# Reordering the load stage of a fused four-layer image kernel and moving the mode-weight split into it

## What was changed

In each step `row_sums` goes ahead of `rest_rows`; `high_rows` moves from the end of a step to an early place of the next one, `band_copy` goes one step later, and `analyse` goes behind both block transposes. A half is loaded by two transfers instead of six (a wrapped edge adds one). For image 0 alone there are four tile buffers instead of two, and the transposes and the analysis have PSUM banks of their own for each parity. The split of the mode weights, eight parts, is done inside image 0's load stage, a part every four halves, with one buffer instead of two; tiles are fetched as soon as the constants have been issued. Two constants are staged at other addresses of `SCR`.

```diff
-        T = [SCR[:, 1408 * u:1408 * (u + 1)].rearrange("p (j r c) -> p j r c", j=2, c=C) for u in range(2)]
+        T = [at.rearrange("p (j r c) -> p j r c", j=2, c=C)
+             for at in (SCR[:, 0:1408], SCR[:, 1408:2816], R1[:, 2048:3456], R1[:, 6144:7552])]
         ta = [SCR[:, 2816 + 1024 * u:3328 + 1024 * u].rearrange("p (j k c) -> p j k c", j=2, c=C) for u in range(2)]
...
         idy = SCR[:, 1280:1408]
-        WM = [R1[:, 2048 * u:2048 * (u + 1)].rearrange("p (n o) -> p n o", o=C) for u in range(2)]
-        W16 = [R1[:, 4096 + 2048 * u:6144 + 2048 * u].bitcast(F16).rearrange(
-            "p (n s o) -> p n s o", s=2, o=C) for u in range(2)]
+        WM = R1[:, 0:2048].rearrange("p (n o) -> p n o", o=C)
+        W16 = R1[:, 4096:6144].bitcast(F16).rearrange("p (n s o) -> p n s o", s=2, o=C)
         WB = [(R1[:, 2048 * i:2048 * (i + 1)] if i < 4 else SCR[:, 2048 * (i - 4):2048 * (i - 3)]).bitcast(F16).rearrange(
...
         o_rows = out.rearrange("b h (p j) c -> b p h (j c)", j=2)
-        c32 = SCR[:, 512:768].rearrange("p (k c) -> p k c", c=C)
-        cv32 = SCR[:, 1024:1792].rearrange("p (k n) -> p k n", n=P)
+        c32 = SCR[:, 6656:6912].rearrange("p (k c) -> p k c", c=C)
+        cv32 = SCR[:, 6912:7680].rearrange("p (k n) -> p k n", n=P)
         CONSTS = [(id32[:], ident), (grp[:], group), (fld[:], fold), (wan[:], w_analysis), (wsy[:], w_synthesis),
...
             return (b * 4 + layer) * NST
+        def columns(a, s):
+            return bank(4 if isinstance(a, int) and s % 2 else 7)[:, 256 * (s % 2):256 * (s % 2) + 256]
+        def turned(a, m):
+            return bank(5 + m) if isinstance(a, int) else bank(6)
+        def slot(a, s):
+            return s % 4 if isinstance(a, int) else s % 2
+        def tile_count(a, s):
+            if isinstance(a, int):
+                return 32 * (s // 4 + (8, 9, 1, 1 + s // 31)[s % 4])
+            return 544 * a + 32 * (s // 2 + s // 31)
         def past(eng):
...
                 sp.sem_inc(s_out[u], 16)
+                sp.sem_inc(s_tile[u], 192 + 64 * u)
             for dst, src in CONSTS:
                 sp.dma_start(dst, src).then_inc(s_const, 16)
-            sp.wait_ge(s_const, 16 * len(CONSTS))
-            sp.wait_ge(s_prep, 10)
-            for j in range(8):
-                u = j % 2
-                if j >= 2:
-                    sp.wait_ge(s_wl, j - 1)
-                sp.dma_start(WM[u], modes[:, 32 * j:32 * j + 32, :]).then_inc(s_wm[u], 16)
-                if j:
-                    sp.wait_ge(s_wl, j)
-                    sp.dma_start(halves[j - 1], W16[1 - u].rearrange("p n s o -> p (n s o)")).then_inc(s_ws[1 - u], 16)
-            sp.wait_ge(s_wl, 8)
-            sp.dma_start(halves[7], W16[1].rearrange("p n s o -> p (n s o)")).then_inc(s_ws[1], 16)
-            for u in range(2):
-                sp.wait_ge(s_ws[u], 64)
             def load(a, s):
-                u = s % 2
-                if s >= 2:
-                    sp.wait_ge(s_tp, a * 64 + 2 * s - 2)
+                u = slot(a, s)
+                back = s - (4 if isinstance(a, int) else 2)
+                if back >= 0:
+                    sp.wait_ge(s_tp, a * 64 + 2 * back + 2)
                     past(sp)
-                    sp.wait_ge(s_s1, a * HALVES + s - 1)
+                    sp.wait_ge(s_s1, a * HALVES + back + 1)
                     past(sp)
+                first, last = 8 * s - 2, 8 * s + 9
+                lo, hi = max(first, 0), min(last, W)
                 for j in range(2):
                     src = x_cols[a, j]
-                    sp.dma_start(T[u][:, j, 2:10, :], src[:, 8 * s:8 * s + 8, :]).then_inc(s_tile[u], 16)
-                    above, below = (8 * s + 254) % 256, (8 * s + 8) % 256
-                    sp.dma_start(T[u][:, j, 0:2, :], src[:, above:above + 2, :]).then_inc(s_tile[u], 16)
-                    sp.dma_start(T[u][:, j, 10:11, :], src[:, below:below + 1, :]).then_inc(s_tile[u], 16)
+                    sp.dma_start(T[u][:, j, lo - first:hi - first, :], src[:, lo:hi, :]).then_inc(s_tile[u], 16)
+                    if lo > first:
+                        sp.dma_start(T[u][:, j, 0:lo - first, :], src[:, W + first:W, :]).then_inc(s_tile[u], 16)
+                    if hi < last:
+                        sp.dma_start(T[u][:, j, hi - first:11, :], src[:, 0:last - W, :]).then_inc(s_tile[u], 16)
             def band_store(a, c):
...
             def halves_of(a, b):
+                lead = 1 if b is not None else 3
                 if a is not None:
-                    load(a, 0)
-                    load(a, 1)
+                    for s in range(lead + 1):
+                        load(a, s)
                 for h in range(AHEAD):
...
                         store(b, h - 1)
-                    if a is not None and 2 <= h + 1 < HALVES:
-                        load(a, h + 1)
+                    if a is not None and h and h + lead < HALVES:
+                        load(a, h + lead)
+                    if b is None and h % 4 == 0:
+                        if h:
+                            sp.wait_ge(s_wl, h // 4)
+                            sp.dma_start(halves[h // 4 - 1], W16.rearrange("p n s o -> p (n s o)")).then_inc(s_ws, 16)
+                        if h < HALVES:
+                            sp.dma_start(WM, modes[:, 8 * h:8 * h + 32, :]).then_inc(s_wm, 16)
                     if a is not None and h % 2 and h >= 5:
...
                         past(sp)
+                if b is None:
+                    sp.wait_ge(s_ws, 128)
                 if a is not None:
...
             def block_turn(a, s, m):
-                pe.wait_ge(s_tile[s % 2], 96 * (a * 16 + s // 2 + 1))
-                if s or m or not isinstance(a, int) or a:
+                pe.wait_ge(s_tile[slot(a, s)], tile_count(a, s))
+                if not isinstance(a, int):
                     pe.wait_ge(s_xin, a * 64 + 2 * s + m)
+                elif 2 * s + m >= 2:
+                    pe.wait_ge(s_xin, 2 * s + m - 1)
                 past(pe)
...
                         r = 2 + 2 * (2 * m + kk)
-                        t = pe.transpose(bank(6)[:, (2 * kk + j) * P:(2 * kk + j + 1) * P], T[s % 2][:, j, r:r + 2, :], id32[:])
+                        t = pe.transpose(turned(a, m)[:, (2 * kk + j) * P:(2 * kk + j + 1) * P], T[slot(a, s)][:, j, r:r + 2, :], id32[:])
                 t.then_inc(s_tp, 1)
...
                 pe.wait_ge(s_rl, a * HALVES + s + 1)
-                if s >= 2:
-                    pe.wait_ge(s_wb, a * HALVES + s - 1)
+                if not isinstance(a, int):
+                    pe.wait_ge(s_wb, a * HALVES + s)
+                elif s >= 2:
+                    pe.wait_ge(s_wb, s - 1)
                 past(pe)
...
                     for part, rows in enumerate((rows_hi, rows_lo)):
-                        t = pe.matmul(bank(7)[:, 256 * (s % 2):256 * (s % 2) + 256], wan[:, j, :], rows[s % 2][:, j, :],
+                        t = pe.matmul(columns(a, s), wan[:, j, :], rows[s % 2][:, j, :],
                                       start=j == 0 and part == 0, stop=j == 1 and part == 1)
...
                         turn(b, 2 * h - 1)
-                    if a is not None and 0 <= h - 2 < HALVES:
-                        analyse(a, h - 2)
                     if a is not None and 0 <= h - 1 < HALVES:
...
                         block_turn(a, h - 1, 1)
+                    if a is not None and 0 <= h - 2 < HALVES:
+                        analyse(a, h - 2)
             halves_of(0, None)
...
             act.wait_ge(s_const, 16 * len(CONSTS))
-            for j in range(8):
-                u = j % 2
-                act.wait_ge(s_wm[u], 16 * (j // 2 + 1))
-                if j >= 2:
-                    act.wait_ge(s_ws[u], 16 * (j // 2))
+            def mode_high(j):
+                act.wait_ge(s_wm, 16 * (j + 1))
+                if j:
+                    act.wait_ge(s_ws, 16 * j)
                     past(act)
-                act.activation(W16[u][:, :, 0, :], WM[u], ACT.Copy, scale=WSCALE).then_inc(s_wh, 1)
+                act.activation(W16[:, :, 0, :], WM, ACT.Copy, scale=WSCALE).then_inc(s_wh, 1)
             def block_copy(a, b, s, m):
...
                 at = 1024 * s + 512 * m
-                act.activation(X[:, at:at + 512], bank(6), ACT.Copy).then_inc(s_xin, 1)
+                act.activation(X[:, at:at + 512], turned(a, m), ACT.Copy).then_inc(s_xin, 1)
             def high_rows(a, s):
...
                 act.wait_ge(s_wa, a * HALVES + s + 1)
-                act.activation(ring[u][:, 256 + 256 * (s % 2):512 + 256 * (s % 2)], bank(7)[:, 256 * (s % 2):256 * (s % 2) + 256],
+                act.activation(ring[u][:, 256 + 256 * (s % 2):512 + 256 * (s % 2)], columns(a, s),
                                ACT.Copy).then_inc(s_wb, 1)
...
                     if a is not None and 0 <= h - 2 < HALVES:
-                        band_copy(a, h - 2)
+                        high_rows(a, h - 2)
```

(40 more changed lines are left out.)

## The program it belongs to

```python
x = x + L0(gn(x))   # two-level 5/3 lifting, channel mixes of the deep bands, inverse, dense, gelu
x = x + L1(gn(x))   # 2-D real FFT, 16x16 modes mixed by complex weights, inverse FFT
x = x + L2(gn(x))   # nearest of 512 code vectors
x = x + L3(gn(x))   # 3x3 convolution, by FFT in the reference, with bias

# the lifting step along one axis, used on columns and rows, twice
d = odd - 0.5 * (even + e_next)
s = even + 0.25 * (d + d_prev)
```

## Baseline

| what | us |
|---|---|
| median of 3 executions (8602.27 to 8614.71) | 8607.34 |
| the profiled execution, its own time | 8597.32 |
| its span in the trace | 8595.5 |
| TensorE busy in the span | 7679.1 (89%) |
| VectorE busy | 6932.1 (81%) |
| ScalarE busy | 5720.8 (67%) |
| GpSimd busy | 3237.4 (38%) |
| constants split, mode weights first fetched | 16.7 |
| first issue of a tile of image 0 | 72.78 |
| `row_sums` of half 0 and of half 31 of image 0 begin | 78.85, 307.20 |
| VectorE in one half there: low rows; lifting of a chunk, every other half | 1.60; 1.79 |
| VectorE, low part of one eighth of the mode weights | 2.29 |
| first work behind the barrier that ends image 0's load stage | 323.7 |

### One profiled run, no edit

One profiled execution on the slowest core, in us unless ns is written; L12 is line 12 of the kernel. 1 busy time (PEld: TensorE's weight loads), 2 busy tenths in 40 slices (PEclk: granted clock), 3 DMA queues, 4 the chain that ended last, 5 costly groups with the idle time before them and its releaser, 6 DMA issues. The chain is left out here.

```text
span 8595.5 us, 212591 instructions
## 1 busy us (share of the span) xinstructions
PE 7679.1 (89%) x65872; PEld 4008.7 (47%) x65872; DVE 6932.1 (81%) x15691; ACT 5720.8 (67%) x9640; POOL 3237.4 (38%) x2964
## 2 busy tenths in 40 slices
PE   2589997899978999889988999889997999988999
PEld 1453355533554345543456434563345633555334
DVE  3579977798877988779877898779976799777984
ACT  2459945598465974669646795468954689455982
POOL 3324453143531445314443244333443244431430
PEclk9989998899988999899998999989998899988999
DMA  5200052000610016100351003410043100530002
GB/s 160 76 36 2 8 153 77 31 2 23 163 58 26 2 46 159 42 22 2 75 152 40 2 2 97 130 41 1 2 121 106 41 2 2 146 90 31 1 4 77
DMA packets 1055310, 483.30 MB, mean 56 GB/s; under 512 B 754816, under 2 KB 1020256, under 8 KB 1044064
## 3 DMA queue, kind: packets, MB, share of 16 engines
q1 hardware_dynamic: 1054304, 470.80, 19.9%
HBM read 295.29 MB, written 175.37 MB: 55 GB/s over the span
## 5 line engine op out<-in xcount | busy, mean ns | idle before, releaser
L730 PE MATMUL PS<-score_hi,R 64*128 64x512 f16 x8192 | 1576.6, 383 | 2.6 <-DVE negsharp L1382 2.3
L997 ACT ACTIVATE SCR<-SCR,negsharp 128x512 fp8e4<-128x512 f32 x2048 | 1330.3, 711 | 0.0
L1382 DVE CUSTOM_DVE_ANT_0 R<-PS,SCR 128x512 f32<-128x512 f32 x2048 | 1323.9, 686 | 7.2 <-PE PS L730 6.2
L997 ACT ACTIVATE SCR<-R,negsharp 128x512 fp8e4<-128x512 f32 x2048 | 1329.4, 711 | 0.1
L1382 DVE CUSTOM_DVE_ANT_0 SCR<-PS,SCR 128x512 f32<-128x512 f32 x2048 | 1324.5, 685 | 3.8 <-PE PS L730 3.2
L1522 POOL TENSOR_TENSOR R<-X,tiny 128x1024 f16<-128x1024 f32 x240 | 454.6, 1894 | 2172.0 <-PE PS L730 2172.0
L458 PE MATMUL PS<-R,conv_hi 128*128 128x512 f16 x3072 | 1016.9, 385 | 48.4 <-POOL R L1473 48.4
L1062 DVE BATCH_NORM_STATS2 bnst<-X 128x6 f32<-128x512 f32 x1536 | 1000.3, 685 | 21.3 <-ACT X L825 13.6
L862 ACT ACTIVATE R<-PS 128x512 f32<-128x512 f32 x512 | 305.9, 597 | 1065.3 <-PE PS L492 1065.0
L760 PE MATMUL PS<-R,code_hi 128*64 128x512 fp8e4 x4096 | 827.1, 400 | 11.6 <-DVE X L1389 11.1
L730 PEld LDWEIGHTS PS<-score_hi,R 64*128 64x128 f16 x8192 | 397.5, 94 | 864.8 <-DVE negsharp L1382 432.7
(11 more groups left out here) (188 smaller groups left out, 16303.0 us busy)
## 6 DMA issues: line engine op xcount, KB each, us to landing
SCR<-x SPq DMA_DIRECT2D x512, 256.0 KB, 3.1
out<-R SPq DMA_DIRECT2D x256, 512.0 KB, 3.2
R<-mode_halves SPq DMA_DIRECT2D x48, 1024.0 KB, 4.8
SCR<-x SPq DMA_DIRECT2D x512, 64.0 KB, 2.8
row_bands<-SCR SPq DMA_DIRECT2D x120, 256.0 KB, 2.5
R<-row_bands SPq DMA_DIRECT2D x48, 512.0 KB, 7.0
SCR<-x SPq DMA_DIRECT2D x512, 32.0 KB, 2.5
SCR<-mode_halves SPq DMA_DIRECT2D x16, 1024.0 KB, 5.9
```

The costliest lines, as they stand in the source:

```text
L730: t = pe.matmul(bank(2 * (k % 3) + q), left[c % 2][rows, pix], table[rows, :], start=i == 0, stop=i == 2)
L997: act.activation(OH[k % 3][t2].bitcast(F8), sharp[(2 * k + t2) % 16], ACT.Exp, bias=negsharp[:, k % 8, t2:t2 + 1], scale=-1.0, saturate=Fa ...
L1382: dve.tensor_tensor_reduce(sharp[(2 * k + t2) % 16], bank(2 * (k % 3) + t2), code_bias, -SHARP, FAR, ALU.add, ALU.min, negsharp[:, k % 8, ...
```

## Timing with the edit

New time over old: 0.9888, so faster.

| | before | after |
|---|---|---|
| median of the runs, us | 8606.06 (8602.27 to 8614.71, 4 runs) | 8507.85 (8503.09 to 8524.32, 4 runs) |
| ratio, 95% interval | | 0.9888 [0.9871, 0.9905] |
| profiled execution, its span | 8595.5 | 8522.5 |
| sums of half 0, of half 31 of image 0 begin | 78.85, 307.20 | 17.48, 233.25 |
| a half of image 0, mean of 31 | 7.37 | 6.96 |

What follows compares the result with a forecast made beforehand. A serial loop, only ahead of the first image, was taken as the bound: start near 17 us, 31 x 5.7 = 177 us and a 16.5 us tail end the stage near 210 instead of 323.7, saving 113: 8494 us, between 8455 and 8535.

Steps and rivals of the forecast that it cites:

- The start of the halves: Image 0's load stage: halves start near 17 us, when the constants are split, no longer behind 72.8 us of mode weights.
- The length of a half: Image 0's load stage: 3.8 + 1.1 + 0.6, about 5.5 us, taken as 5.7 instead of 7.4; 31 halves take 177 us.
- the chain: Image 0, every other half: sums, 1.6 us low rows, 1.8 us lifting, carry; every fourth, 2.3 us of mode weights before lifting.
- GpSimd's wait in front of the rests: Image 0's load stage: 24.4 us of 100, for ScalarE's high parts, should go as rests follow the next half's sums.
- The transfers: Image 0's load stage: 3.6 us a half plus at most 1.5 for the weights moved inside, so 5.1, near the loop's time.
- The other seven load stages: TensorE is busy 99.12 us of 100 with the convolution, so fewer transfers and earlier sums buy nothing there.
- The way to a slower end: Convolution stages: high parts wait for an output copy; links 1.0 us longer stall TensorE 0.6 us in 224 halves, 8628 us; slower 0.05.

## Afterwards

### Why the prediction was right in the sum and off in two of its terms

The forecast was 8494 us, 113 us faster; measured were 8507.85, 98 us faster, ratio 0.9888 [0.9871, 0.9905]. The main cause is a shorter load stage ahead of the first image, 251.2 us instead of 323.7, by two things of the change: with the split of the mode weights alone put back ahead of it the kernel took 8543.85 us, 36 us more, and with the old order of the half steps alone put back 8563.56 us, 56 us more. By the traces the stage ended 38.6 and 37.4 us later in these two runs. The two were not put back together, so that they simply add is not shown, and the extra buffers and the merged transfers were not tried alone; what 36 and 56 us leave of the 98 is less than the runs of one kernel differ.

**The start of the halves: right.** The forecast let them begin near 17 us, when the constants are split, instead of 78.85; they began at 17.48.

**The length of a half: the term that was mis-sized.** The forecast took 5.7 us for one of image 0's 32 halves; measured were 6.96, so the 31 halves took 215.8 us and not 177, 39 us more. Of the 51 us that it expected from the loop 13 came. It had the chain right: sums, low rows, the mode weights' low part in every fourth half, lifting, carry. The halves alternate as that chain says, 3.77 us, then 8.98, or 11.37 with the mode weights. Its 3.8 us of GpSimd's own work are the 3.77 us of every second half. What it missed is that the reordering puts GpSimd's work beside VectorE's low rows, and that one of these, begun behind an instruction of GpSimd, stands until that is nearly done. It priced low rows at the 1.6 us that they took while GpSimd stood idle. Beside GpSimd, from 100 to 200 us, the 512-element instruction took 1401 ns in the mean instead of 692, and the two of 256 elements 897 to 983 ns instead of 421, and the profile books this standing as VectorE's busy time. Over the 32 halves these three instructions grew from 49.1 to 105.5 us. That it is the second input in SBUF, and neither the traffic nor the chain's length, is shown by the run that moved just that input of the two shorter ones to PSUM: they fell to 417 ns, a half to 6.29 us, the stage ended 21.9 us earlier, and the kernel took 8486.27 us. With the old order put back the three took 692 and 421 ns again. The longer instruction, left with two inputs in SBUF, stayed at 1394 ns. So the two shorter ones are shown to make 21 of the 39 us; the other 18 no run took away, and that the longer one, 0.7 us slower in the mean, makes most of them was not shown. The forecast also let GpSimd's wait in front of the rests go; of 24.4 us in 100, 11.2 stayed.

The Trainium skill has this rule in "SBUF — State Buffer", section "Who interferes with whom": a VectorE instruction with two SBUF inputs contends with a GpSimd instruction that reads SBUF, and the order of issue decides which of the two blocks. The trace agrees in both orders: VectorE's instruction of 0.69 us, begun 0.08 us behind a GpSimd instruction of 1.15 us, took 1.62, and where VectorE began first, the same GpSimd instruction, 0.05 us behind it, took 1.63.

**The transfers: right that they do not set the loop.** The forecast put them at 5.1 us a half, just under its chain. With 14 of the 16 MB of mode weights left out the DMA share fell from 0.81 to 0.60 and the stage shortened by only 4.5 us; the kernel took 8504.71 us.

**The other seven load stages: wrong that nothing is to be had there.** TensorE, busy with the convolution beside them, had 99.12 us of 100, and the forecast took that as no room for fewer transfers or another order. The missing 0.9 us of 100 was the room: each stage became 2.7 us shorter, 310.1 to 307.4, 19 us in all, a fifth of the gain; with the old order put back they took 309.7, so it is the order that does nearly all of it. In the convolution of image 0 TensorE's transposes had waited three times for ScalarE's copies, 0.79, 0.97 and 0.87 us; after the change they waited there no more, and with the old order three times again, 0.6 to 1.0 us. ScalarE, in that stage, had waited 20.3 us in all for lifted bands to be stored, and 18.0 with the old order; after the change it did not. That it is the later step of the column copy (`band_copy`) was only read from these waits. VectorE's shorter low-rows instructions grew there too, from 422 to 808 ns in the mean, but the stages became shorter all the same.

**The way to a slower end: right that it does not happen, by a small margin.** The forecast feared that in the convolution stages TensorE would come to the analysis of a half before GpSimd had its rest ready, and gave the rest a margin of 0.4 us. In the half looked at the rest ended at 1093.68 us and the analysis began at 1094.13, 0.45 us later, without a wait. In the whole of that stage TensorE waited for a rest once, 2.1 us, behind the last convolution.

The loop's miss, 39 us too hopeful, and the seven stages' 19 us, too cautious, go against each other. So the sum came out closer than its terms, and that part of its closeness is luck.

### What to carry to other kernels

When a reordering makes two engines overlap that took turns before, don't price their instructions by the turns: look which VectorE instructions read two tensors from SBUF, and whether GpSimd will now work beside them. One of the inputs in PSUM was enough to let them run here, and it cost nothing, as a bank stood idle in this stage. A busy share of 99% in a stage is not a proof that its order has nothing to give: multiply the missing share by the stage and by how often it runs. Here 0.9% of 310 us, seven times, is about the 19 us that came.

### What was unexpected of the hardware

The blocked VectorE instructions look busy, not idle: VectorE's busy time in the load stage went from 46.40 to 83.51 us of 100, and the waits list does not hold the difference. GpSimd was held up less, its two adds at 1341 to 1395 ns in the mean instead of 1264 to 1267, its rest at 1249 instead of 1152.

TensorE's mean granted clock in that stage fell from 1.00 to 0.57, between its levels of 2.4 and 1.2 GHz, with about the same busy share, 39.59 and 38.92 us of 100. In the durations of the transposes it does not show: by the trace they took 421 to 422 ns from 17.3 to 60 us, where the clock was 1.00, and 408 to 421 ns from 100 to 200 us, where it was 0.57. What it costs otherwise was not isolated.
